# Three PSUM banks shared by the gate and up products and three for the down products in the last stage of a two-layer transformer kernel

## The edit

The two gate banks and two up banks become one ring of three banks: the gate product of step k goes to bank 2k mod 3, the up product to bank (2k+1) mod 3. The bank that is freed becomes a third bank for the down products. The waits follow: the gate product of step k waits for the up product of step k-2 to have been evicted, the up product for the gate product of step k-1; the down products of step k wait for the sum of step k-3 instead of k-2. The number of instructions and the order on each engine stay the same.

```diff
-        psg = ctx.enter_context(nc.psum_tensor("tpsg", [P, 2, QB], F32))
-        psu = ctx.enter_context(nc.psum_tensor("tpsu", [P, 2, QB], F32))
-        psd = ctx.enter_context(nc.psum_tensor("tpsd", [P, 2, 4, D], F32))
+        psr = ctx.enter_context(nc.psum_tensor("tpsr", [P, 3, QB], F32))
+        psd = ctx.enter_context(nc.psum_tensor("tpsd", [P, 3, 4, D], F32))
...
+        def gate_bank(k):
+
+            return psr[:, 2 * k % 3, :]
+
+        def up_bank(k):
+
+            return psr[:, (2 * k + 1) % 3, :]
...
                 pe.wait_ge(hid_done, k + 1)
-                if k >= 2:
-                    pe.wait_ge(summed, k - 1)
+                if k >= 3:
+                    pe.wait_ge(summed, k - 2)
                 for j in range(4):
-                    last = nc.tensor.matmul(psd[:, k % 2, j, :], hid[:, k % NH, P * j:P * (j + 1)], dn[:, e, :],
+                    last = nc.tensor.matmul(psd[:, k % 3, j, :], hid[:, k % NH, P * j:P * (j + 1)], dn[:, e, :],
                                             start=True, stop=True)
...
                     if k >= 2:
-                        pe.wait_ge(gate_low, k - 1)
-                    nc.tensor.matmul(psg[:, k % 2, :], gu[:, e, 0, :], hc, start=True, stop=True).then_inc(gate_mm, 1)
-                    if k >= 2:
                         pe.wait_ge(up_out, k - 1)
-                    nc.tensor.matmul(psu[:, k % 2, :], gu[:, e, 1, :], hc, start=True, stop=True).then_inc(up_mm, 1)
+                    nc.tensor.matmul(gate_bank(k), gu[:, e, 0, :], hc, start=True, stop=True).then_inc(gate_mm, 1)
+                    if k >= 1:
+                        pe.wait_ge(gate_low, k)
+                    nc.tensor.matmul(up_bank(k), gu[:, e, 1, :], hc, start=True, stop=True).then_inc(up_mm, 1)
...
-                nc.scalar.activation(low[:, k % 2, :], psg[:, k % 2, :], ACT.Relu, bias=bcol[:, 0, e:e + 1], scale=-1.0).then_inc(gate_low, 1)
+                nc.scalar.activation(low[:, k % 2, :], gate_bank(k), ACT.Relu, bias=bcol[:, 0, e:e + 1], scale=-1.0).then_inc(gate_low, 1)
...
-                nc.scalar.activation(up[:, k % NH, :], psu[:, k % 2, :], ACT.Identity, bias=bcol[:, 1, e:e + 1],
+                nc.scalar.activation(up[:, k % NH, :], up_bank(k), ACT.Identity, bias=bcol[:, 1, e:e + 1],
...
-                    out, part, w = acc[:, c % 2, j, :], psd[:, k % 2, j, :], wt[:, c // 2, 4 * (c % 2) + j, e:e + 1]
+                    out, part, w = acc[:, c % 2, j, :], psd[:, k % 3, j, :], wt[:, c // 2, 4 * (c % 2) + j, e:e + 1]
```

## The program it belongs to

```python
def _L1_ffn_ref(hidden_states, router_weight, gate_up_proj, gate_up_proj_bias, down_proj, down_proj_bias):
    ...
    x = hidden_states.reshape(-1, Ht)
    logits = x @ router_weight
    top_vals, top_idx = jax.lax.top_k(logits, K)
    scores = jax.nn.softmax(top_vals, axis=-1)
    w = jnp.zeros((T, E), x.dtype).at[jnp.arange(T)[:, None], top_idx].set(scores)
    gu = jnp.einsum('th,ehf->tef', x, gate_up_proj) + gate_up_proj_bias
    gate = gu[..., ::2]
    up = gu[..., 1::2]
    gate = jnp.minimum(gate, LIMIT)
    up = jnp.clip(up, -LIMIT, LIMIT)
    glu = gate * jax.nn.sigmoid(gate * ALPHA)
    act = (up + 1.0) * glu
    down = jnp.einsum('tei,eih->teh', act, down_proj) + down_proj_bias
    out = jnp.einsum('te,teh->th', w, down)
    return out.reshape(Bt, St, Ht)
```

## Where the time went without the edit

| what | value |
|---|---|
| time, median of 3 runs | 4595.02 us (4591.1 to 4595.79) |
| profiled execution, its own time | 4596.46 us |
| profiled execution, span | 4594.6 us |
| TensorE busy over the span | 4205.0 us (92%) |
| VectorE busy over the span | 3941.9 us (86%) |
| ScalarE busy over the span | 3679.5 us (80%) |
| 4380 to 4595 us: TensorE, VectorE, ScalarE busy | 191.20, 162.44, 134.23 us |

### Its profile

The page is one execution under the profiler, slowest core; times in us unless marked ns, Lnnn a source line. Parts: engine busy times, 40 slices in busy tenths (PEclk is TensorE's granted clock), DMA queues, the critical chain, the costliest instruction groups (busy, mean ns, idle before and its releaser), DMA issues. The chain is left out here.

```text
span 4594.6 us, 93687 instructions
## 1 busy us (share of the span) xinstructions
PE 4205.0 (92%) x31701; PEld 1762.2 (38%) x31701; DVE 3941.9 (86%) x4506; ACT 3679.5 (80%) x4726; POOL 721.6 (16%) x727
## 2 busy tenths in 40 slices
PE   5999999999999999999999999876999999999998
PEld 2333333333333333333333333363555555555555
DVE  6999999999999999999999999845666666666677
ACT  6999999999999999999999999624444444444465
POOL 0100000000000000000000000044444445444400
PEclk7999999999999999999999999778999999999999
DMA  6201011011010110110101101311000000000000
GB/s 231 97 32 40 31 36 38 29 40 34 33 40 30 37 38 29 40 33 33 40 30 37 37 30 57 109 49 27 3 3 2 3 4 3 4 2 3 17 8 12
DMA packets 75956, 160.79 MB, mean 35 GB/s; under 512 B 14237, under 2 KB 35965, under 8 KB 68833
## 3 DMA queue, kind: packets, MB, share of 16 engines
q1 hardware_dynamic: 73734, 154.44, 10.1%
q0 software_dynamic: 2048, 4.21, 0.3%
HBM read 124.71 MB, written 38.04 MB: 35 GB/s over the span
## 5 line engine op out<-in xcount | busy, mean ns | idle before, releaser
L715 ACT ACTIVATE wave<-ps_steps 128x1024 f32<-128x1024 f32 x2560 | 2485.9, 1447 | 2.5 <-PE ps_steps L671 2.5
L751 DVE SCALAR_TENSOR_TENSOR acc<-wave,acur,acc 128x2048 f32<-128x2048 f32 x1024 | 2410.2, 2354 | 49.4 <-ACT wave L715 13.4
L671 PE MATMUL ps_steps<-mrow,kneg 52*128 52x512 bf16 x5120 | 992.6, 384 | 59.7 <-ACT wave L715 50.9
L671 PE MATMUL ps_steps<-qst,kneg 52*128 52x512 bf16 x5120 | 971.9, 376 | 0.0
L671 PE MATMUL ps_steps<-mrow,kst 52*128 52x512 bf16 x5120 | 971.8, 376 | 0.0
L671 PE MATMUL ps_steps<-qst,kst 52*128 52x512 bf16 x5120 | 971.8, 376 | 0.0
L1662 ACT ACTIVATE pr<-ps_s,nb 128x640 f32<-128x640 f32 (+7 forms) x512 | 375.6, 738 | 536.8 <-DVE nb L1716 535.4
L1698 POOL TENSOR_TENSOR pr<-pr,ri 128x640 f32<-128x640 f32 (+7 forms) x512 | 577.6, 1147 | 631.3 <-DVE ri L1721 630.3
L1716 DVE TENSOR_REDUCE nb<-ps_s 128x1 f32<-128x640 f32 (+7 forms) x512 | 364.1, 753 | 335.0 <-PE ps_s L1542 335.0
L671 PEld LDWEIGHTS ps_steps<-mrow,kneg 52*128 52x128 bf16 x5120 | 245.4, 93 | 1044.5 <-ACT wave L715 1015.6
L703 ACT ACTIVATE wt<-acc 128x2048 f32<-128x2048 f32 x257 | 601.4, 2340 | 3.1 <-DVE acc L751 3.1
(11 more groups left out here) (280 smaller groups left out, 2882.0 us busy)
## 6 DMA issues: line engine op xcount, KB each, us to landing
qst<-qs SPq DMA_DIRECT2D x128, 240.0 KB
qst<-qs SPq DMA_DIRECT2D x128, 160.0 KB
qs<-qp SPq DMA_DIRECT2D x20, 768.0 KB, 6.8
qst<-qs SPq DMA_DIRECT2D x128, 80.0 KB
w<-in_w SPq DMA_DIRECT2D x32, 256.0 KB
ks<-kp SPq DMA_DIRECT2D x4, 1536.0 KB, 10.1
kst<-ks SPq DMA_DIRECT2D x128, 48.0 KB
kneg<-ks SPq DMA_DIRECT2D x128, 48.0 KB
```

The source lines that it names most:

```text
L671: last = nc.tensor.matmul(ps[:, slot[m], a, :], k, q, start=start, stop=stop, skip_group_check=True)
L715: nc.scalar.activation(wave[:, f, qh, :, :], ps[:, slot[m], :, :], ACT.Sin, scale=TURN).then_inc(sines, 1)
L751: nc.vector.scalar_tensor_tensor(out=total, in0=wave[:, f], scalar=acur[:, w, f:f + 1], in1=total, op0=ALU.mult, op1=ALU.add).then_inc(sum ...
```

## Timing with the edit

New time over old: 0.9941, so faster.

| | before | after |
|---|---|---|
| time, median | 4594.55 us (4591.1 to 4595.79, 4 runs) | 4568.03 us (4563.33 to 4569.78, 4 runs) |
| profiled execution, span | 4594.6 us | 4568.0 us |
| last stage, first gate product to the end of the span | 4594.6 - 4365.3 = 229.3 us | 4568.0 - 4365.7 = 202.3 us |
| TensorE busy, 4365 us to the end | 205.76 us | 192.22 us |
| TensorE idle between its first and last instruction of the stage, 4365.3 to 4589.3 and 4365.7 to 4561.4 us, less the busy time | 18.2 us | 3.5 us |

The ratio is 0.9941, 95% interval 0.9929 to 0.9953: the kernel became 26.5 us faster. The whole difference lies in the last stage, 27.0 us in the profiled executions. Before the change that stage takes 229 us, not about 210 us.

What follows compares the result with a forecast made beforehand. The prediction took the last stage to be bound by a nearly full TensorE whose down products wait for VectorE's sums: 4595 - 12 (waits) - 2 (clock) + 1 (up products held) = 4582 us, range 4576 to 4591 us.

Steps and rivals of the forecast that it cites:

- The cause: Last stage: TensorE's down products wait for VectorE's sums of step k-2, their bank being taken; 17.7 us in 25 waits.
- The idle time: Last stage: 12 of 17.7 us of TensorE's waits go; up products waiting for the gate's eviction cost 0 to 2 us.
- What was feared: Last stage: some waits stay where VectorE is full for several steps or ScalarE waits for VectorE's variance.
- The step that failed: Last stage: TensorE needs 0.86, 0.87 and 1.13 us, 2.86 us a step, against quiet steps of 2.91 us.
- The clock's term: Last stage: three dips of the granted clock after longer waits cost an estimated 4 us, of which 2 us are gained.
- The way to the other side: Last stage: ScalarE holds up products 4 to 5 us per 16-step group, clock drops: 4605 us; chance of slower 0.03.

## Review

### Why the prediction named the right cause and half the gain

**The cause is the one that was named.** Before the change TensorE was held 25 times, 17.7 us in all, because the bank for its down products still waited for VectorE to add up the products of two steps before. Now that VectorE may be one step further behind, its bursts of routing, bias and finishing hold TensorE once only, for 1.4 us in the last steps. This is shown three ways: with the third bank in place but the old wait the kernel took 4594.51 us, as before (4594.53 us); with the shared ring and two down banks 4594.69 us; and with the old banks, but the down products issued one step later, 4564.65 us, against 4568.03 us of the change. So the gain comes from one step of slack between TensorE and VectorE and from nothing else in the change.

**The idle time was put a little too low.** The prediction took 12 of the 17.7 us of waits as gain and put 1 us against it for the up products, which in the shared ring wait for the gate's eviction. TensorE's idle time in the stage fell from 18.2 to 3.5 us, 14.7 us. What was feared, full stretches of VectorE and ScalarE held by its side work, costs one wait of 2.0 us.

**The step that failed is the price of a wait.** The prediction took TensorE's own work for 0.86 + 0.87 + 1.13 = 2.86 us a step, from the chain, and concluded that the quiet steps, 2.91 us, had almost nothing to give. But the 1.13 us is the time of down products that had waited. After the change the quiet step is 2.61 us, down products 0.89 us, with the same instructions. The difference, 0.24 us, is paid once for each wait; I call it a refill. With one needless wait added to each step, the step went from 2.61 to 2.95 us, of which about 0.11 us was idle in the trace and 0.23 us busy. The quiet steps of the kernel before show the same price, and that a delay can be too short to stand as idle time:

```profile
4555.93 1.13 PE L1945 MATMUL tpsd<-dn,hid 128*128 128x128 f32 x8 [0.25 <-DVE acc L2182]
4557.76 1.02 PE L1960 MATMUL tpsu<-hT,gu 128*128 128x512 f32 x2
4558.65 1.13 PE L1945 MATMUL tpsd<-dn,hid 128*128 128x128 f32 x8
4559.62 1.02 PE L1957 MATMUL tpsg<-hT,gu 128*128 128x512 f32 x2
4561.75 1.13 PE L1945 MATMUL tpsd<-dn,hid 128*128 128x128 f32 x8 [0.25 <-DVE acc L2182]
```

The down products of 4558.65 us start 0.89 instead of 0.86 us after the up product, and the gate product follows them after 0.97 instead of 0.89 us: 0.11 us that no view books as a wait. Two steps without a wait take 2 x 2.61 = 5.22 us; with 0.25 us of idle time, one refill of 0.24 us and these 0.11 us they take the 5.82 us that stand between 4555.93 and 4561.75 us. By this the 25 waits of before cost 25 x 0.24 = 6 us beside the 17.7 us that the view of waits shows, the two of after 0.5 us, and nine down products of before that started late without idle time an estimated 1.3 us; 6.8 us went. The prediction had no term for it. By the Trainium skill, "TensorE: Matmul & The Clock Gate", section "Step-by-step: what each phase is for", the drain of one matmul overlaps the fill of the next when they follow at once; the trace agrees, since two products that follow at once start 0.86 us apart while each is recorded with 1.02 us. No run shows where in the engine the 0.24 us go.

**The clock's term was too small as well.** The prediction counted three dips and 4 us, and took 2. The kernel before has five stretches of 10 us with a granted clock of 0.82 to 0.84 while TensorE had work. Such a mean is the level of 1.2 GHz, half of the other, for 3.2 to 3.6 us of the 10, and costs TensorE the work of 1.6 to 1.8 us where it is never idle at that level (from 4476.5 to 4483.2 us the clock was 0.50 and TensorE busy for all 6.7 us). The five together make 8.5 us. After the change there is one dip in the stage's busy part, 0.93 and 0.90 over two such stretches, 1.7 us, after the 2.0 us wait. So the low level costs an estimated 6.8 us less; this term was read from the two traces, no run isolates it.

**The sum.** Idle 14.7, refilling about 6.8, clock about 6.8, less 1.3 us because the stage's end after TensorE's last instruction grew from 5.3 to 6.6 us: 27.0 us, by which the stage became shorter; the whole kernel gained 26.5 us. Forecast were 13 us: 12, 2 and -1. Idle is split from busy by the traces, and the busy time fell by 13.5 us; its two parts are estimates.

**The way to the other side did not come.** The prediction's rival had ScalarE's norms and table loads hold the up products for 4 to 5 us at each of four places. They hardly held them: the ring without the third bank took 4594.69 us, and with it there is one wait for ScalarE's eviction, 2.0 us with the clock dip behind it. It stands at the one square root that ScalarE does amid the steps, for which it first waits for VectorE:

```profile
4415.01 0.22 ACT L2001 ACTIVATE sd<-sd 128x16 f32<-128x16 f32 x1 [2.66 <-DVE sd L2107]
4417.37 1.12 PE L1967 MATMUL tpsr<-hT,gu 128*128 128x512 f32 x2 [2.05 <-ACT gate_low L2043]
```

### What to carry to other kernels

Where one engine's bursts hold another through a buffer, count how many steps apart the wait lets them be; one step more can be had from a third buffer or from issuing the held products one step later, and here the second needed one number changed. Take the floor of TensorE's work from the distance of starts in steps without a wait, not from the chain's share in steps with one. Price each of its waits at its idle time plus a refill (here 0.24 us) plus what a fallen clock takes, which together came to nearly twice the idle time (27.0 us of stage for 14.7 us of idle time).

### What the runs showed of the hardware

- A wait of TensorE that ends as soon as its own last matmul has ended costs 0.34 us from start to start: 1.13 instead of 0.86 us ahead of the waiting matmul and 0.96 instead of 0.89 us behind its group. Two thirds of this stand in the rows as busy time.
- Waits of the same length did not always lower the granted clock. Both of these lines are of the kernel before; the clock was 0.82 in the 10 us from 4470 us and 1.00 in that from 4530 us, shown below them.

```profile
4475.28 1.13 PE tpsd L1945 x8
4531.14 1.13 PE tpsd L1945 x8
```

```profile
4530.00:4540.00 10.00, 8.45 (x36) 4.97 (x37) 8.49 (x28) 4.56 (x7) 0.00 (x0) 1.00 0.09 26
```

  TensorE had been idle 1.88 us before the first and 1.89 us before the second. By the Trainium skill, "TensorE: Matmul & The Clock Gate", section "What's actually happening", the clock has two levels, 1.2 and 2.4 GHz, set by how busy the engine has been; the rows agree on the two levels, since in such a dip a gate product is recorded with up to 2.08 us instead of 1.02 us.
